# Latent attention products padded to 128 rows and columns, row clearing behind the weight loads, routing and shared steps moved between pipeline steps

**Profile.** One profiled execution on the slowest core, in us unless ns is written; L12 is line 12 of the kernel. 1 busy time (PEld: TensorE's weight loads), 2 busy tenths in 40 slices (PEclk: granted clock), 3 DMA queues, 4 the chain that ended last, 5 costly groups with the idle time before them and its releaser, 6 DMA issues.

```text
span 772.1 us, 13342 instructions
## 1 busy us (share of the span) xinstructions
PE 592.8 (77%) x3494; PEld 496.5 (64%) x3494; DVE 490.1 (63%) x1663; ACT 316.5 (41%) x724; POOL 313.3 (41%) x377
## 2 busy tenths in 40 slices
PE   3868998876398885169877389999689999999800
PEld 2435554555287774148766367888579999999700
DVE  4569777675354542797767678776745565555448
ACT  2657755332044552035433055444335445545400
POOL 3325336444324556452135677700004444444410
PEclk9889998668589998569996579999879999999955
DMA  7673001011356542630003246622214444444277
GB/s 250 216 241 102 1 2 43 28 43 57 98 159 187 149 145 89 226 115 1 1 28 118 74 133 199 204 86 62 83 49 133 134 127 131 139 131 129 84 283 281
DMA packets 57638, 91.97 MB, mean 119 GB/s; under 512 B 9184, under 2 KB 39840, under 8 KB 57568
## 3 DMA queue, kind: packets, MB, share of 16 engines
q1 hardware_dynamic: 46816, 61.35, 25.9%
q0 software_dynamic: 10752, 29.77, 10.6%
HBM read 54.90 MB, written 36.18 MB: 118 GB/s over the span
## 4 chain that ended last, share of the span: by engine, by line
PE 47%; DVE 20%; issue 11%; POOL 8%; DMA 7%; ACT 4%; SPq 3%; POOLq 0%; DVEq 0%; ACTq 0%
DVE x L1310 5%; PE gu_bank L1416 5%; PE pair_bank L1416 5%; PE gu_bank L1418 4%; PE gu_bank L1417 4%; PE pair_bank L1417 4%; PE pair_bank L1418 4%; PE bank L1678 3%; PE bank L1416 3%; PE bank L1417 3%; PE bank L1418 3%; DMA xs<-x_rows 3%; POOL rstd L555 3%; POOL x_rows L584 2%; POOL x L572 2%
## 5 line engine op out<-in xcount | busy, mean ns | idle before, releaser
L607 POOL DMA_INDIRECT y_rows<-ysb,dst x128 | 123.1, 962 | 216.7 <-ACT ysb L772 193.1
L584 POOL DMA_INDIRECT x_rows<-xn,xidx x96 | 101.9, 1061 | 34.3 <-issue 26.9
L1263 DVE TENSOR_TENSOR sT_lo<-bank,sT_hi 128x512 fp32r<-128x512 f32 (+1 forms) x64 | 37.9, 592 | 79.1 <-ACT sT_hi L779 79.0
L1416 PE MATMUL gu_bank<-w,sx_hi 128*128 x256 | 86.4, 338 | 1.5 <-DVE hs L1258 0.9
L1417 PE MATMUL gu_bank<-w,sx_hi 128*128 x256 | 80.4, 314 | 0.0
L1418 PE MATMUL gu_bank<-w,sx_lo 128*128 x256 | 80.4, 314 | 0.0
L555 POOL TENSOR_TENSOR rstd<-ve,mhalf 128x1 f32<-128x1 f32 x64 | 34.8, 552 | 100.8 <-DVE ve L907 100.8
L772 ACT ACTIVATE ysb<-pair_bank 128x512 f32<-128x512 f32 x64 | 38.2, 598 | 62.8 <-PE pair_bank L1733 36.8
L765 ACT ACTIVATE sgs<-gu_bank 128x352 f32<-128x352 f32 (+1 forms) x64 | 27.8, 435 | 72.5 <-PE gu_bank L1418 72.5
L1310 DVE SCALAR_TENSOR_TENSOR x<-yg,wj,x 128x256 f32<-128x256 f32 x96 | 42.1, 512 | 22.6 <-DMA yg<-y_rows 22.6
L1678 PE MATMUL bank<-ident,xs 128*128 128x128 f32 x256 | 41.8, 290 | 16.3 <-DMA xs<-x_rows 11.0
(11 more groups left out here) (274 smaller groups left out, 1764.4 us busy)
## 6 DMA issues: line engine op xcount, KB each, us to landing
xs<-x_rows SPq DMA_DIRECT2D x128, 132.0 KB
yg<-y_rows SPq DMA_DIRECT2D x24, 512.0 KB, 7.5
w_raw<-ffn_w SPq DMA_DIRECT2D x17, 384.0 KB, 3.7
raw<-ffn_w SPq DMA_DIRECT2D x22, 256.0 KB, 2.9
x_rows<-zeros SPq DMA_DIRECT2D x2, 2112.0 KB, 13.4
sh_raw<-ffn_w SPq DMA_DIRECT2D x6, 384.0 KB, 6.3
x<-x_in SPq DMA_DIRECT2D x4, 512.0 KB, 8.0
y_rows<-ysb,dst POOLq DMA_INDIRECT x128
```

What stands on the lines that cost most here:

```text
L584: pool.indirect_dma_start(x_rows[n], bass.IndirectOffsetOnAxis(ap=xidx[n][:, b, j:j + 1], axis=0), xn[n][:, b, :], None).then_inc(sent_ok[ ...
L607: pool.indirect_dma_start(y_rows[n], bass.IndirectOffsetOnAxis(ap=dst[:, s:s + 1], axis=0), ysb[n][:, i % 2, j * D:j * D + D], None).then_ ...
L1263: dve.tensor_tensor(sT_lo[n][:, i % 2, :], bank[4 + i % 2][:, 0:NH[n]], sT_hi[n][:, i % 2, :].bitcast(F32), ALU.subtract).then_inc(spa["hT ...
L1416: pe.matmul(to, w[0], xv[0], start=start, stop=False)
```

**Starting point.**

| | before |
|---|---|
| time, median of 3 runs | 774.16 us (771.69 to 775.39) |
| profiled execution, time | 773.88 us |
| its span | 772.1 us |
| mean granted TensorE clock | 0.863 |
| TensorE busy | 592.8 us, 77% |
| VectorE busy | 490.1 us, 63% |
| ScalarE busy | 316.5 us, 41% |
| GpSimd busy | 313.3 us, 41% |

**Reference program.**

```python
def _L0_xattn_ref(input1, input2, theta_w, theta_b, phi_w, phi_b, g_w, g_b, ln_gamma, ln_beta, out_w, out_b):
    # B, DIM1, DIM2, LATENT, T = (16, 128, 128, 64, 256)
    theta_x = jnp.einsum('ld,bdt->btl', theta_w, input2) + theta_b
    phi_x = jnp.einsum('ld,bdt->blt', phi_w, input1) + phi_b[:, None]
    p = jax.nn.softmax(jnp.einsum('btl,bls->bts', theta_x, phi_x), axis=-1)
    g_x = jnp.einsum('ld,bdt->btl', g_w, input1) + g_b
    t_x = jnp.einsum('bts,bsl->blt', p, g_x)
    mu = jnp.mean(t_x, axis=(1, 2), keepdims=True)
    var = jnp.var(t_x, axis=(1, 2), keepdims=True)
    h = (t_x - mu) * jax.lax.rsqrt(var + LN_EPS) * ln_gamma + ln_beta
    h = jax.nn.relu(h)
    w_t = jnp.einsum('ol,blt->bot', out_w, h) + out_b[None, :, None]
    return w_t + input2

def _L0_ffn_ref(x, Wr, bias, Wg, Wu, Wd, sWg, sWu, sWd):      # TOPK = 2, E = 16, hidden 128
    probs = jax.nn.softmax(xt @ Wr.T + bias, axis=-1)
    topk_val, topk_idx = jax.lax.top_k(probs, TOPK)
    w = topk_val / (jnp.sum(topk_val, axis=-1, keepdims=True) + EPS)
    ...
    shared = jax.nn.silu(xt @ sWg) * (xt @ sWu) @ sWd
    return (routed + shared).reshape(b, s, h)

x = x + jnp.tanh(g_xattn[0]) * _L0_xattn_ref(_layernorm(x, axis=-1), ctx_2048, ...)
x = x + jnp.tanh(g_ffn[0]) * _L0_ffn_ref(_layernorm(x, axis=-1), ...)
...
```

**Patch.** Latents: the theta product has 128 weight columns, 64 of them zero, and the phi and g products become one of 128 columns, so `thph` has 128 rows. The values are no longer computed by two products from `xn`; two transposes of `thph` yield them (`turn_g`, `values_out`). Scores, weighing, means and output product run over 128 rows or columns, padded with zeros (weighing: with the neighbouring columns, whose rows aren't read). The two means products of a step become one of two columns. The streaming products without use ahead of the latents are six instead of two for items 2 and 3. The clearing of `x_rows` is issued after the last expert weight load instead of in the middle. The router parts and placement of the first two blocks are spread over three steps: the parts from the weight sum on stand one step later, rank and placement two; the shared steps start at steps 17, 19, 21 and 24 instead of 18, 20, 22 and 24, VectorE takes their parts at the end of a step, and the hidden, low, down and add parts of the last one stand behind the last step.

```diff
-        txmv = sb("txmv", [LAT, 2, 2])
-        mu = sb("mu", [LAT, 4, 1])
-        dmu = sb("dmu", [LAT, 2, 1])
-        q2 = sb("q2", [LAT, 2, 1])
-        hve = sb("hve", [LAT, 2, 1])
-        hrstd = sb("hrstd", [LAT, 2, 1])
+        txmv_all = sb("txmv_all", [P, 2, 3])
+        txmv = txmv_all[0:LAT, :, :]
+        lat_col = sb("lat_col", [LAT, 10, 1])
+        mu, dmu, hve, hrstd = lat_col[:, 0:4, :], lat_col[:, 4:6, :], lat_col[:, 6:8, :], lat_col[:, 8:10, :]
...
-        lw = at("lw", ODD + 2, [P, 3, LAT])
-        low = at("low", ODD + 2.75, [LAT, P])
-        ones = at("ones", ODD + 3.25, [LAT, LAT])
-        lb = at("lb", ODD + 3.5, [LAT, 8])
-        lob = at("lob", ODD + 3.53125, [P, 8])
+        lw = at("lw", ODD + 2, [P, 4, LAT])
+        low = at("low", ODD + 3, [P, P])
+        ones = at("ones", ODD + 3.5, [P, LAT])
+        lb = at("lb", ODD + 3.75, [P, 8])
+        lob = at("lob", ODD + 3.78125, [P, 8])
...
-        thph = [part(f"thph{i}", 2 * D, ODD, LAT)[:, :].rearrange("p (a t) -> p a t", a=2) for i in range(2)]
-        g_sb = [part(f"g_sb{i}", 2 * LAT, ODD)[:, :] for i in range(4)]
+        thph = [part(f"thph{i}", 2 * D, ODD)[:, :].rearrange("p (a t) -> p a t", a=2) for i in range(2)]
+        g_all = part("g_all", 4 * 3 * LAT, ODD)[:, :].rearrange("p (i n) -> p i n", i=4)
+        g_sb = [g_all[:, i, :] for i in range(4)]
...
-        hu = [part(f"hu{i}", D, ODD, LAT)[:, :] for i in range(2)]
+        hu_all = part("hu_all", 2 * D, ODD)[:, :].rearrange("p (i t) -> p i t", i=2)
+        hu = [hu_all[0:LAT, i, :] for i in range(2)]
...
+        def rank_lag(blk):
+            return RANK + 2 if blk < 2 else RANK
+
+        def ranked_before(step):
+
+            return sum(step > PER * k + PER - 1 + rank_lag(k) for k in range(NBLK))
...
-        SH0 = NB + 2
+        SH_AT = (NB + 1, NB + 3, NB + 5, NB + 8)
...
             for t in range(2, NE + 1):
-                if t == NB // 2:
-                    sp.wait_ge(const_ok, N_CONST)
-                    for n in range(2):
-                        sp.dma_start(x_rows[n].rearrange("(e r) d -> r e d", e=NE)[0:P, :, :],
-                                     zeros[:].unsqueeze(1).to_broadcast([P, NE, DX])).then_inc(zero_ok, 16)
                 sp.wait_ge(w0s["lo"], t - 1)
                 sp.dma_start(w0_raw[t % 2][:], ffn_w[0][t]).then_inc(w0_ok[t % 2], 16)
+            sp.wait_ge(const_ok, N_CONST)
+            for n in range(2):
+                sp.dma_start(x_rows[n].rearrange("(e r) d -> r e d", e=NE)[0:P, :, :],
+                             zeros[:].unsqueeze(1).to_broadcast([P, NE, DX])).then_inc(zero_ok, 16)
...
-            pool.memset(ones[:], 1.0 / LAT).then_inc(const_ok, 1)
+            pool.memset(ones[:], 0.0).then_inc(const_ok, 1)
             pool.memset(ones_b[:], 1.0).then_inc(const_ok, 1)
             pool.memset(ones_f[:], 1.0).then_inc(const_ok, 1)
             pool.memset(cnt[:, 0, :], 0.0).then_inc(const_ok, 1)
             pool.memset(zeros[:], 0.0).then_inc(const_ok, 1)
             pool.memset(xn[0][:, :, D:DX], 0.0).then_inc(const_ok, 1)
-            pool.wait_ge(const_ok, 7)
+            pool.memset(txmv_all[:], 0.0).then_inc(const_ok, 1)
+            pool.memset(hu_all, 0.0).then_inc(const_ok, 1)
+            pool.memset(g_all[:, :, 2 * LAT:3 * LAT], 0.0).then_inc(const_ok, 1)
+            pool.memset(lw[:, 1, :], 0.0).then_inc(const_ok, 1)
+            pool.wait_ge(const_ok, 11)
+            pool.memset(ones[0:LAT, :], 1.0 / LAT).then_inc(const_ok, 1)
+            pool.memset(low[LAT:P, :], 0.0).then_inc(const_ok, 1)
+            pool.wait_ge(const_ok, 13)
+            pool.memset(lb[LAT:P, 0:2], 0.0).then_inc(const_ok, 1)
+            pool.wait_ge(const_ok, 14)
...
-            def scatter_some(n, step, first, per_step):
-
-                ready = TOPK[n] * PER * max(0, min(NBLK, (step - first) // PER))
+            def scatter_some(n, step, blocks, per_step):
+
+                ready = TOPK[n] * PER * blocks
                 scatter(n, min(ready, sent[n] + per_step))
...
-                scatter_some(0, i, RANK, 2)
+                scatter_some(0, i, ranked_before(i), 2)
...
-                    if u == NE:
-                        act.wait_ge(zero_ok, 32)
...
             def latents_out(b):
                 act.wait_ge(a0["thph"], b + 1)
                 if b >= 2:
                     act.wait_ge(a0["sc"], b - 1)
+                    act.wait_ge(a0["gT"], b - 1)
                 for j in range(2):
-                    act.activation(thph[b % 2][:, j, :], bank[A_THPH][0:LAT, j * D:j * D + D], ACT.Identity,
+                    act.activation(thph[b % 2][:, j, :], bank[A_THPH][:, j * D:j * D + D], ACT.Identity,
                                    bias=lb[:, j:j + 1]).then_inc(a0["thph_sb"], 1)
+
+            def values_out(b):
+                act.wait_ge(a0["gT"], b + 1)
                 if b >= 4:
                     act.wait_ge(a0["tx"], b - 3)
-                act.activation(g_sb[b % 4], bank[A_G][:, 0:2 * LAT], ACT.Copy).then_inc(a0["g_sb"], 1)
+                if b == 0:
+                    act.wait_ge(const_ok, N_CONST)
+                act.activation(g_sb[b % 4][:, 0:2 * LAT].rearrange("p (c l) -> p c l", c=2),
+                               bank[A_G][:, 0:D].rearrange("p (c l) -> p c l", c=2)[:, :, LAT:P],
+                               ACT.Copy).then_inc(a0["g_sb"], 1)
...
+                    if n == 1 and k == 2 * PER:
+                        dve.wait_ge(zero_ok, 32)
...
-                dve.scalar_tensor_tensor(q2[:, b % 2, :], dmu[:, b % 2, :], dmu[:, b % 2, :],
-                                         txmv[:, b % 2, 1:2], ALU.mult, ALU.add).then_inc(a0["q"], 1)
+                dve.scalar_tensor_tensor(txmv[:, (b + 1) % 2, 0:1], dmu[:, b % 2, :], dmu[:, b % 2, :],
+                                         txmv[:, b % 2, 2:3], ALU.mult, ALU.add).then_inc(a0["q"], 1)
...
-                        (OUT, row_stats(1, lambda b: dve.wait_ge(a0["x"], b + 1))), (LOGITS + 1, r0[5]),
-                        (OUT, row_aggregate(1)), (LOAD, two(row_eps(0))), (LOGITS + 1, r0[6]), (SCORES, sums),
-                        (OUT, row_eps(1)), (LOGITS + 1, r0[7]), (MEAN, tx_mean), (VAR, tx_var),
-                        (MEAN, tx_deviation), (LOGITS + 1, r0[8]), (VAR, tx_centred), (MEAN, tx_square),
-                        (LOGITS + 1, r0[9]), (WEIGH, tx_stats), (OUT, normalise(1)), (WEIGH, tx_aggregate),
+                        (OUT, row_stats(1, lambda b: dve.wait_ge(a0["x"], b + 1))), (LOGITS + 2, of_blocks((0, 1), r0[5])), (LOGITS + 1, of_blocks((2, 3), r0[5])),
+                        (OUT, row_aggregate(1)), (LOAD, two(row_eps(0))), (LOGITS + 2, of_blocks((0, 1), r0[6])), (LOGITS + 1, of_blocks((2, 3), r0[6])), (SCORES, sums),
+                        (OUT, row_eps(1)), (LOGITS + 2, of_blocks((0, 1), r0[7])), (LOGITS + 1, of_blocks((2, 3), r0[7])), (MEAN, tx_mean), (VAR, tx_var),
+                        (MEAN, tx_deviation), (LOGITS + 2, of_blocks((0, 1), r0[8])), (LOGITS + 1, of_blocks((2, 3), r0[8])), (VAR, tx_centred), (MEAN, tx_square),
+                        (LOGITS + 2, of_blocks((0, 1), r0[9])), (LOGITS + 1, of_blocks((2, 3), r0[9])), (WEIGH, tx_stats), (OUT, normalise(1)), (WEIGH, tx_aggregate),
                         (TURN_X, split_rows(1, A_ROWS)), (LOAD, two(normalise(0))), (VAR, tx_scaled),
-                        (LOGITS, router_logits(0)), (RANK, router_place(0))):
+                        (LOGITS, router_logits(0)),
+                        (RANK + 2, of_blocks((0, 1), router_place(0))), (RANK, of_blocks((2, 3), router_place(0)))):
                     if 0 <= i - lag < NB:
                         stage(i - lag)
+                shared_in_drain(i)
...
+            def shared_in_drain(i):
+
+                for k in range(SH_STEPS[0] - 1):
+                    if i == SH_AT[k] + 3:
+                        shared_add(0, k)
+                    if i == SH_AT[k] + 1:
+                        shared_hidden(0, k)
+                    if i == SH_AT[k] + 2:
+                        shared_low(0, k)
+
             for i in range(A_STEPS):
-                during(shared_hidden, i, SH0 + 1)
                 first_attention(i)
-                during(shared_low, i, SH0 + 1)
-                during(shared_add, i, SH0 + 2)
+            shared_hidden(0, SH_STEPS[0] - 1)
             count_tiles(0)
+            shared_low(0, SH_STEPS[0] - 1)
             fill_table(0)
             take_table(0)
+            shared_add(0, SH_STEPS[0] - 1)
...
-            def keep_streaming(to):
+            def keep_streaming(to, count):
 
                 pe.wait_ge(w0s["hi"], 1)
-                for _ in range(2):
+                for _ in range(count):
                     pe.matmul(to, w0[:, 0:P], w0[:, P:P + BLK], start=True, stop=True)
 
             def latents(b):
@@ -1506,15 +1544,20 @@
                     pe.wait_ge(ctx_ok[b // PER], 16)
                 if b >= 1:
```

(93 more changed lines are left out.)

4 lines of the change are left out of this document (2 added, 2 removed).

**Effect.** Faster: a run takes 1.5% less time than it did.

| | before | after |
|---|---|---|
| time, median | 774.07 us (771.69 to 775.39, 4 runs) | 763.48 us (759.25 to 767.33, 4 runs) |
| ratio to before | 1 | 0.9849, 95% interval 0.9801 to 0.9897 |
| profiled execution: time, span | 773.88, 772.1 us | 762.51, 760.7 us |
| mean granted TensorE clock | 0.863 | 0.869 |
| first latent rstd on GpSimd | 55.32 us | 46.52 us |

The account below looks back on a forecast made before the run. Bound by a chain of waits in the first 204 us: weight stream, TensorE-set steady steps, drain. Gains 7 + 4 - 3 + 3 + 5.5 - 1 = 15.5 us, plus 1.5 for clock: 17 us, so 757 us, range 745 to 767.

Parts of the forecast that it names:

- The clearing: Weight stream: row clearing issued behind the expert weight loads gives back most of ScalarE's 8.3 us wait, 7 us.
- The steady step: Steps of about 6.7 us, set by TensorE: fewer passes save 0.45 us each, 4 us over nine or ten; padding adds nothing.
- The clock behind a stop: First routing blocks: removing the 1.48 us wait also removes some slower clock behind it; both together 3 us.
- Six streaming products instead of two: Slower early steps: eight extra streaming products for the third and fourth latent blocks cost 3 us.
- The spread routing: First routing blocks: spreading them removes TensorE's 1.48 us wait and some of the slower clock behind it, 3 us.
- The drain: Last 76 us: router part beside the shared product gives 3 to 4 us, earlier shared work 2, higher clock 1.5.
- The last down product and the table: End of the drain: the last down product hides behind the last eight row scatters; the slower case has both behind the scatters.
- The fear that the later placements would pile up scatters: Nearest forecast case, slower: later first-block placements stretch early steps, last down product and table follow scatters; about 779 us, chance 0.02.
- All on the path, all in the first 204 us: The change acts in the first 204 us; the whole 17 us gain falls before the expert rows, fully on the path.

**Why the prediction was right in the time, and wrong in three of its steps.**

**The main cause.** The change takes 1.5% off (ratio 0.9849, 0.9801 to 0.9897), as the rest of two gains and one loss in the first attention and its drain (the last steps of its pipeline, in which the shared expert runs). The gains are the late clearing and the padded, fewer latent products; the loss is the new order of the shared expert's steps. By the time of the last placement, read in each trace: 191.79 us before the change; 173.69 us with the clearing and the latent products alone, 18.1 us earlier; 173.68 us with the spread routing as well; 185.57 us with the new shared order on top, 11.9 us later. The whole kernel without the new shared order took 752.02 us (ratio to before 0.9638), with it 763.48 us (0.9849). The forecast was 757 us. Three of its steps failed: it put the padding at nothing, it charged 3 us for streaming products that cost none, and it gave the new order in the drain 7 us of gain where it loses 12. Too little gain ahead of the drain and a gain of the wrong sign in it offset each other, so that the time came near is in good part luck.

**The clearing: right.** The forecast gave 7 us back of an 8.3 us wait of ScalarE for weights, by issuing the clearing of the rows behind the weight loads. Put back in the middle of the changed kernel, the clearing brought that wait from 2.8 to 11.7 us and cost 9.3 us at the first latent rstd (a column of the latent layer norm, once per batch item), 6.9 us at the last placement and 8 us in the time by the ratios (10.9 by the medians); moved alone in the kernel before, it brought the first rstd from 55.32 to 47.20 us. The wait had the name of the weight load, but its cause was a transfer ahead of it in the same queue.

**The steady step: mis-sized, and by a wrong sentence.** The forecast counted 0.45 us a step for the removed passes and said that the padding adds nothing, as the number of moving columns stays. The step fell from 6.74 to 5.55 us, by 1.19. With the same products at 64 rows or columns again it was 6.44 us: 0.89 us of the fall is the padding, 0.3 us the removed passes. What costs is in the main the change of shape between neighbours: eight a step with the 64-wide products, two in the padded step, so about 0.15 us each (0.89 / 6, an estimate). It is charged to the unchanged neighbours too: the two streaming products, always 128 by 128, go from 0.64 to 0.55 us. The Trainium skill, TensorEngine Tiling (Array Packing), section Key Properties, has the sentence "Changing tiling mode (not just tile) drains the TensorE"; the trace agrees with a cost at each change of shape, and no run here shows what happens inside. From item 3 to item 10 what the changed kernel is ahead of the old one grows from 8.4 to 16.8 us, by 8.4. About 2.6 us of that come from the routing, so the forecast had 4 us for what brought about 5.8.

**The clock behind a stop: in the forecast only as a part of the routing's 3 us.** In both kernels run with the 64-wide products and the late clearing, TensorE stopped for 1.07 and 1.47 us at the first routing block and then stood at half clock for some 25 and 17 us: granted 0.51 from 96 to 120 us in one, 0.50 from 104 to 112 us in the other, while its rows show it busy for all of that time. In the five profiles of padded kernels no window of 8 us between 88 and 112 us shows less than 0.80, and three of the five show 1.00 throughout. The changed kernel stops there too, 0.72 and 1.16 us (the rows at 89.22 and 92.57), and stays at 1.00. But the kernel before, with 64-wide products and a stop of 1.48 us, shows 0.79 from 104 to 112 us, about 3.4 us at half clock; the padded kernel with the old routing shows 0.92 and 0.87 from 88 to 104 us, which is 3.4 us as well. And the changed kernel itself stands at 0.50 from 115 to 124 us, busy for 8.52 of the 9 us, behind a later stop of TensorE. The Trainium skill, TensorE: Matmul & The Clock Gate, section What's actually happening, puts it as "the default state is throttled, and activity releases the throttle"; the 0.50 and 1.00 of these windows agree with levels of 1.2 and 2.4 GHz, but the trace also shows 0.50 for some 25 us in which the rows of TensorE have no pause. That the padding lets the clock return sooner is not shown.

**Six streaming products instead of two: a cost that wasn't there.** The forecast charged 3 us for the extra streaming products of two early items. With the clearing late in all of them, the first latent rstd comes at 46.52 us with six, at 46.77 us with six and the products 64 wide, and at 47.20 us with two and the products 64 wide. TensorE had room there: in the changed kernel it is busy for 9.84 us of the 14 from 16 to 30 us, and for 13.64 of the 16 from 30 to 46 us.

**The spread routing: forecast 3 us, not settled.** The router parts of the first two blocks were spread over three steps. That saved 2.6 us from item 6 to item 10. With the old shared order in both, the last placement without it came at the same time (173.69 and 173.68 us), the median time was 4.5 us higher, and the intervals overlap.

**The drain: the wrong sign.** The new order starts the shared expert's steps one step earlier, at 17, 19 and 21 instead of 18, 20 and 22, and puts VectorE's parts of them at the end of a step. The forecast saw VectorE take the last shared gate and up result ahead of the last router part, concluded that moving this away frees 3 to 4 us, and added 2 us for starting a step earlier and 1.5 us for the clock. It read one wait at the end and not what the other three shared steps do to the latent chain, which still runs then. The wait it read did shrink, from 3.48 to 2.04 us, but the stretch from the rstd of item 15 to the last placement took 23.2 us before and with the old shared order, and 26.6 us with the new one; the rest was lost ahead of item 15 (159.00 against 150.51 us). The clock did not rise either: 0.70 in the changed kernel's drain, 0.72 before. In all the new order cost 11.9 us at the last placement. These rows of the changed kernel show how, here TensorE's timeline (start, us; in brackets the idle time before):

```profile
139.92 0.58 PE L1454 MATMUL pair_bank<-w,sh_hi 128*128 128x256 f32 x1 [3.21 <-DVE sh_lo L1243]
...
155.34 1.22 PE L1616 MATMUL bank<-hu_all,low 128*128 128x256 f32 x2 [5.79 <-ACT hu_all L746]
```

And VectorE's timeline of the same stretch:

```profile
139.19 0.68 DVE L1243 TENSOR_TENSOR sh_lo<-sh_h,sh_hi 128x512 fp32r<-128x512 f32 x1
...
147.40 0.48 DVE L1163 SCALAR_TENSOR_TENSOR x<-bank,tg,x 128x256 f32<-128x256 f32 x1 [7.54 <-PE bank L1616]
```

TensorE stands 3.21 us until VectorE has done the low part, the last thing of its step. Then TensorE works through the shared down and the next gate and up products, 6.9 us, while VectorE stands 7.54 us for the latent output product behind them. Then TensorE stands again, 5.79 us, until ScalarE has come to `hu` behind the shared expert's part. The engines take turns instead of overlapping. In the old order the low part is made one step ahead of its product, and TensorE waits 2.0 us for it in the drain instead of 11.3. Moving only the low part to the beginning of the step gave 3.4 of the 11.9 us at the last placement; counted from item 10 on, where that execution was 3.4 us behind in unchanged steps, it gave 6.8 of 11.7 us, and the wait for the low part fell from 11.3 to 5.2 us. How the rest divides between the other places and the steps 17, 19, 21 instead of 18, 20, 22 was not tried.

**The last down product and the table: right.** They did stay behind the scatters: the table is ready at 196.24 us (its last operation starts at 195.97 and takes 0.27), the last scatter is issued at 195.94 and lands 2.45 us later. The fear that the later placements would pile up scatters came true only a little: the last 20 go out without a pause, but the last is issued 10.4 us after the last placement, where in the kernel before it was 9.6 us.

**All on the path, all in the first 204 us: not shown.** At the last scatter the changed kernel leads by 5.5 us; its span is shorter by 11.4. The other 6 us lie in the expert pairs of block 0, whose code is unchanged: from the first row load to the first operation behind the pairs, 102.1 us before and 95.6 us after. In the eight kernels profiled this stretch took 95.6 to 102.1 us, without an order that follows a part of the change (99.8 us with the old shared order, 98.2 without the spread as well). It is left as unexplained; of the 11.4 us that the profiled execution is shorter, and by which the forecast came near, 6 us come from there.

**What to carry to other kernels.**

Between small products, keep the shape of TensorE's operands the same: zero rows or columns that bring a 64-wide product to 128 were free here, and each change of shape cost about 0.15 us and touched the neighbours. When a step of a pipeline is moved to clear the end of a chain, look at each engine that feeds it in the steps before: an operand made last in the same step in which it is used turns an overlap into turns, and the wait shows on both engines in alternation. A wait named after a load may belong to a bulk transfer issued ahead of it.

**What the runs showed of the hardware that was not expected.**

- A change between products of 128\*128, 64\*128, 128\*64 and 64\*64 cost about 0.15 us on average at full clock (6.44 against 5.55 us a step, eight changes against two).
- With 64-wide products among them, TensorE was granted 0.51 of its clock for 24 us (96 to 120 us) while its rows show it busy throughout. In the changed kernel, all padded, those steps ran at 1.00 from 96 to 112 us, and a later stretch, 115 to 124 us, at 0.50; the kernel before, not padded, fell for about 3.4 us only (0.79 from 104 to 112 us).
- Unchanged code behind the first attention took between 95.6 and 102.1 us over eight profiles of eight kernels, as much as a small change is worth.
